# Loads of x in four pieces, issued between the stores of a tile

**Trace summary.** The page is one execution under the profiler, slowest core; times in us unless marked ns, Lnnn a source line. Parts: engine busy times, 40 slices in busy tenths (PEclk is TensorE's granted clock), DMA queues, the critical chain, the costliest instruction groups (busy, mean ns, idle before and its releaser), DMA issues.

```text
span 751.5 us, 10853 instructions
## 1 busy us (share of the span) xinstructions
PE 636.6 (85%) x3392; PEld 528.3 (70%) x3392; DVE 561.9 (75%) x837; ACT 315.2 (42%) x374; POOL 381.5 (51%) x336
## 2 busy tenths in 40 slices
PE   4666588979798997979799897979899797979993
PEld 3445477767687786868688686868778686868763
DVE  5999867768686786869587676868678686858773
ACT  6766533524344352434344343434334243434421
POOL 0333453735457373645556463545637364555645
PEclk9875699999899899989999999999989998999997
DMA  7586289999999999999999999999999999999998
GB/s 289 208 331 259 122 304 422 391 389 413 360 423 379 417 397 400 426 373 422 379 427 380 420 417 383 426 378 427 372 421 399 401 425 378 421 373 426 416 418 369
DMA packets 40624, 285.15 MB, mean 379 GB/s; under 512 B 4513, under 2 KB 4641, under 8 KB 37921
## 3 DMA queue, kind: packets, MB, share of 16 engines
q1 hardware_dynamic: 40608, 284.97, 94.5%
HBM read 24.90 MB, written 260.05 MB: 379 GB/s over the span
## 4 chain that ended last, share of the span: by engine, by line
PE 36%; DMA 27%; POOL 15%; DVE 10%; issue 4%; ACT 4%; SPq 2%; POOLq 0%; ACTq 0%; DVEq 0%
DMA y<-ring 27%; PE psum L297 17%; PE psum L299 16%; POOL ring L476 15%; DVE w_sb L424 6%; DVE ring L452 3%; PE psum L290 3%; ACT ring L379 3%; SPq L262 1%; DMA x_sb<-x 1%; DVE xl_t L439 1%; SPq L250 1%; ACT xh_t L408 0%; ACT w_sb L351 0%; ACT x_twice L365 0%
## 5 line engine op out<-in xcount | busy, mean ns | idle before, releaser
L297 PE MATMUL psum<-w_sb,xh_t 128*128 128x512 f32 (+7 forms) x1440 | 506.3, 368 | 92.2 <-DVE ring L452 75.2
L476 POOL TENSOR_TENSOR ring<-ring,x_sb 128x128 f32<-128x128 f32 (+8 forms) x330 | 380.8, 1179 | 363.8 <-ACT ring L379 363.4
L452 DVE TENSOR_TENSOR ring<-psum,x_sb 128x256 f32<-128x256 f32 (+4 forms) x694 | 439.7, 686 | 155.4 <-DMA y<-ring 143.2
L299 PE MATMUL psum<-w_sb,xl_t 128*128 128x512 f32 (+7 forms) x1440 | 471.9, 354 | 0.0
L297 PEld LDWEIGHTS psum<-w_sb,xh_t 128*128 128x128 f32 x1440 | 291.0, 202 | 165.4 <-DVE ring L452 99.3
L379 ACT COPY ring<-psum 128x1024 f32<-128x1024 f32 (+1 forms) x149 | 149.3, 1003 | 388.1 <-PE psum L299 237.3
L299 PEld LDWEIGHTS psum<-w_sb,xl_t 128*128 128x128 f32 x1440 | 291.6, 202 | 22.8
L439 DVE TENSOR_TENSOR xl_t<-psum,xh_t 128x1024 fp32r<-128x1024 f32 (+1 forms) x81 | 80.4, 993 | 20.2 <-ACT xh_t L408 19.7
L290 PE MATMUL psum<-ident,x_twice 128*128 128x128 f32 x512 | 73.6, 283 | 11.6 <-ACT x_twice L365 8.5
L408 ACT CAST xh_t<-psum 128x1024 fp32r<-128x1024 f32 (+1 forms) x81 | 67.9, 839 | 28.9 <-PE psum L290 28.6
L290 PEld LDWEIGHTS psum<-ident,x_twice 128*128 128x128 f32 x512 | 60.1, 146 | 23.8 <-issue 14.6
(11 more groups left out here) (1 smaller groups left out, 0.1 us busy)
## 6 DMA issues: line engine op xcount, KB each, us to landing
y<-ring SPq DMA_DIRECT2D x256, 992.0 KB, 5.7
x_sb<-x SPq DMA_DIRECT2D x15, 1024.0 KB, 8.1
w_raw<-w SPq DMA_DIRECT2D x5, 1024.0 KB, 7.6
w_raw<-w SPq DMA_DIRECT2D x1, 1536.0 KB, 11.1
w_raw<-w SPq DMA_DIRECT2D x2, 512.0 KB, 4.9
x_sb<-x SPq DMA_DIRECT2D x1, 896.0 KB, 5.9
w_raw_last<-w SPq DMA_DIRECT2D x1, 256.0 KB, 5.9
x_sb<-x SPq DMA_DIRECT2D x1, 128.0 KB, 2.6
```

The source lines that it names most:

```text
L297: nc.tensor.matmul(in_psum(slot, lo, hi), xh_t[:, LEFT[lo], :], w_sb[:, lo * D:hi * D], start=True, stop=False)
L299: last = nc.tensor.matmul(in_psum(slot, lo, hi), xl_t[:, LEFT[lo], :], w_sb[:, lo * D:hi * D], start=False, stop=True)
L452: last = nc.vector.tensor_tensor(in_ring(lo, hi), in_psum(n % SLOTS, lo, hi), right_factors((half + 1) % X_BUFS, lo, hi), ALU.mult)
L476: last = nc.gpsimd.tensor_tensor(in_ring(lo, hi), in_ring(lo, hi), right_factors((half + 1) % X_BUFS, lo, hi), ALU.mult)
```

**Old kernel.**

| | before |
|---|---|
| time, median of 3 runs | 753.92 us (751.74 to 756.5) |
| the profiled execution: its own time, its span | 751.74 us (the nearest of the three), 751.5 us |
| PE busy | 636.6 us (85%) |
| DVE busy | 561.9 us (75%) |
| ACT busy | 315.2 us (42%) |
| POOL busy | 381.5 us (51%) |
| DMA moved | 285.15 MB, mean 379 GB/s |
| DMA queue q1, share of 16 engines | 94.5% |
| chain of waits: PE / DMA / POOL / DVE | 36% / 27% / 15% / 10% |

**Task.**

```python
idx_i, idx_j = np.triu_indices(F, k=1)
vi = inputs[:, idx_i, :]
vj = inputs[:, idx_j, :]
vidots = jnp.einsum('bpd,pde->bpe', vi, W)
return vidots * vj
```

**Modification.** Every load of x from the third tile on is cut into four pieces of 8 fields (256 KB), each issued behind stores 1, 3, 5 and 7 (c = 0, 2, 4, 6) of the tile after the one that freed the buffer. The semaphore of a buffer rises by 16 for each piece, and ScalarE waits for all of them.

```diff
+X_PIECE_AFTER = (0, 2, 4, 6)
+X_PIECES = len(X_PIECE_AFTER)
+X_PIECE = F * D // X_PIECES
...
-            def stores(order, body, half):
+            def stores(order, body, half, tile_before=None):
...
                     sp.dma_start(y[body * 2 + (half + 1), c, :, :],
                                  in_ring(c * CHUNK, (c + 1) * CHUNK)).then_inc(stored[c % RING], 16)
+                    if tile_before is not None and c in X_PIECE_AFTER:
+                        load_x_piece(*tile_before, X_PIECE_AFTER.index(c))
...
-            def load_x(body, half):
+            def load_x_piece(body, half, piece):
 
                 buf = (half + 1) % X_BUFS
-                sp.dma_start(x_sb[:, buf, :], x[body * 2 + (half + 3), :, :]).then_inc(x_loaded[buf], 16)
+                lo, hi = piece * X_PIECE, (piece + 1) * X_PIECE
+                sp.dma_start(x_sb[:, buf, lo:hi], x[body * 2 + (half + 3), :, lo:hi]).then_inc(x_loaded[buf], 16)
...
             stores(FIRST, 0, -1)
-            load_x(0, -1)
-            with sp.Fori(0, BODIES - 1) as body:
-                for half in range(2):
-                    stores(STEADY, body, half)
-                    load_x(body, half)
-            stores(STEADY, BODIES - 1, 0)
-            load_x(BODIES - 1, 0)
-            stores(STEADY, BODIES - 1, 1)
+            stores(STEADY, 0, 0, tile_before=(0, -1))
+            stores(STEADY, 0, 1, tile_before=(0, 0))
+            with sp.Fori(1, BODIES) as body:
+                stores(STEADY, body, 0, tile_before=(body - 1, 1))
+                stores(STEADY, body, 1, tile_before=(body, 0))
...
-                    loaded_at = body * 16 + 16 * (1 + tile // 2)
+                    loaded_at = body * (16 * X_PIECES) + 16 * (1 + tile // 2 * X_PIECES)
```

**Effect.** Slower: a run takes 16.1% more time than it did.

The changed kernel takes 877.37 us (873.97 to 878.19, 4 runs), beside 753.67 us for the kernel before (4 runs). The ratio is 1.1614, 95% interval 1.1574 to 1.1654, so the change costs 123.7 us, or 8.8 us for each of the 14 tiles whose x is loaded in pieces.

What follows compares the result with a forecast made beforehand. The prediction took DMA to bound the steady tiles: 753.9 us, plus 84 us for a 6 us stop in each of 14 tiles, less 7 us from spreading the load, gives 831 us, range 790 to 868.

Steps and rivals of the forecast that it cites:

- DMA bounds the steady tiles, 43.3 us each: In 344 to 388 us DMA is busy the whole time at 404 GB/s; a tile takes about 43.3 us.
- The last piece is issued behind store 7 and lands some 7 us later: Store 7 goes out at 383.14 us; the last piece of x, one queue place later, lands near 390 us.
- ScalarE waits at place 14 of its list, PE at place 17 (the transposes), and store 8 can't go out: ScalarE stands ahead of its copy of fill 14; store 8 needs fills 14 and 15, so the queue empties once a tile.
- From the landing to store 8 takes some 5 us: Doubling of 1.05 us, copy of 1.01, GpSimd's multiply of 2.55 and issue of 0.4 lead to the next store, some 5 us.
- Some 2 us more until bytes flow; 5 to 7 us in all, "say 6": After store 8's issue, an estimated 2 us until bytes flow; 6 us on the path in each of 14 tiles, 84 us added.
- Half a microsecond a tile back from spreading, 7 us: Spreading the load of x saves 0 to 2 us a tile; half a microsecond a tile gives 7 us back.
- The other side, 719 us: Pieces between stores travel at 428 GB/s, saving up to 2.5 us a tile, 35 us in all; chance of faster 0.04.
- the ring: Part of the 719 us case: the ring that stores are sent from hides ScalarE's wait for x.

**Why the prediction was right in direction and too small.**

The main cause of the measured outcome: the last quarter of x goes out only behind store 7 of a tile, and ScalarE, which works in order, waits for all four quarters before it doubles the next tile's first 8 fields. GpSimd and VectorE finish the results in fills, and a store takes 31 of their pairs. The copy of fill 14 stands behind that doubling and fill 15 stands behind the transposes of the doubled fields on TensorE. Store 8 needs both, so nothing can be issued after the last quarter, and the queue runs dry for 8.8 us in each of 14 tiles: 123.7 us. With the pieces left as they are and each waited for by itself, the kernel took 750.0 us instead of 877.37.

- **DMA bounds the steady tiles, 43.3 us each.** Right: one tile is 43.07 us at a DMA share of 1.00.
- **The last piece is issued behind store 7 and lands some 7 us later.** Right: it is issued 0.5 us after store 7, and a piece lands 7.1 us after its issue (median).
- **ScalarE waits at place 14 of its list, PE at place 17 (the transposes), and store 8 can't go out.** Right: ScalarE waited 13.3 to 14.5 us once a tile and PE 12.0 to 13.3 us. With one whole load at the same place, uncut, the kernel took 872.17 us.
- **From the landing to store 8 takes some 5 us.** This step failed: it measured 6.67 us, in all 14 stops, as the forecast followed the wrong chain. That was one chain alone, doubling, copy of fill 14, and GpSimd's multiply, which ended 4.4 us after the landing. The chain that ends last is that of fill 15: doubling, eight transposes, the cast, VectorE's subtraction, and the product, which ends over 6.6 us after the landing. In it the transposes took 1.97 us, where eight such transposes took 1.03 to 1.04 us in the kernel before: PE had stood 12.09 us, and the clock granted to it in that stretch was 0.50, the lower level of 1.2 GHz.

The windows view of the changed kernel for the stretch of those transposes, and of the kernel before for eight that came without such a stand (the last three columns are clock, DMA share, GB/s):

```profile
445.07:447.04 1.97, 1.97 (x10) 1.97 (x10) 0.00 (x0) 0.86 (x1) 1.03 (x1) 0.50 0.00 0
```

```profile
381.39:382.42 1.03, 1.03 (x11) 1.03 (x10) 1.03 (x2) 0.61 (x1) 0.00 (x0) 1.00 0.99 416
```

By the Trainium skill, page "TensorE: Matmul & The Clock Gate", section "Part 1: The HAM clock gate (the 'warmup' mystery)", an idle array runs at 4/8 of its clock and a busy one at 8/8; these rows agree, with 0.50 and 1.00. The difference of the two rows, 0.9 us, is an estimate of what the low clock is worth in the 8.8 of a tile.

- **Some 2 us more until bytes flow; 5 to 7 us in all, "say 6".** The 2 us were close: with the thinning of the last packets the DMA engines stood 1.0 us ahead of the landing, bytes flowed 0.8 us after the issue, and some 0.3 us of standing is spread over the rest of the tile. But 5 + 2 is 7, and the forecast gave no reason to take 6; with the right chain it is 6.67 + 2.1 = 8.8. Over 14 tiles the term was 84 us and measured 124.
- **Half a microsecond a tile back from spreading, 7 us.** Hardly there in the changed kernel: the DMA engines worked 42.9 us in its tile and 43.07 us in the old one. In the kernel in which each piece is waited for by itself the gain was near this size, 0.63% (interval 0.44 to 0.82%), some 5 us; what it comes from wasn't tested.
- **The other side, 719 us.** Spreading saves no 2.5 us a tile. Its premise, read from the fall of the rate to 221 GB/s during the load, takes a lower rate for time that spreading gives back. But the pieces took the DMA engines as long as the whole load did (42.9 beside 43.07 us a tile), and spread pieces without the long wait brought 5 us in all and not 35. Nor did the ring hide the wait.

The measured time is 46 us above the forecast: some 23 us from the chain (14 times 1.67 us), 14 us from taking 6 for 7, and 7 us from the saving that was taken off; the rest, about 2 us, is the 2 us a tile that measured 2.1.

Left open: how much of the 0.63% comes from the spread of the load. In the kernel that took 750.0 us, VectorE's longest wait for a store fell from 4.7 to 2.3 us, and TensorE's mean granted clock was 0.967 instead of 0.920. Neither was tested alone.

**What to carry to other kernels.**

A load that is queued behind stores can't go out before the work that those stores wait for. So for each such load, take the last store ahead of it and the first instruction that waits for it, and count how many more stores can be issued that don't need what that instruction holds back. Here it was none, and the queue ran dry once a tile, cut or uncut; with three such stores the loss was 1.4 us a tile instead of 8.8. When a load is cut, cut its wait too: a wait for all the pieces is a wait for the last. When a stop is priced, follow each input of the first blocked store back to the landing and take the longest chain, with the in-order work that stands ahead of it on every engine, and an array that comes out of an idle stretch at half its clock.

**What the runs showed of the hardware that was not expected.**

The time that SP takes to issue a load went by its place far more than by its size. The tile view of x on SP's queue (min/median/max ns, first and last start) has the whole load of 1 MB in the kernel before, at the end of a tile:

```profile
L262 SPq DMA_DIRECT2D x_sb<-x x14: 354/355/426, 103.6 to 664.6; - x14
```

The same whole load behind store 7:

```profile
L268 SPq DMA_DIRECT2D x_sb<-x x14: 1025/1064/1492, 119.2 to 788.3; - x14
```

The pieces behind stores 1, 3, 5 and 7, and then four in a row at the end of a tile:

```profile
L268 SPq DMA_DIRECT2D x_sb<-x x56: 700/1298/1746, 105.8 to 798.4; - x56
```

```profile
L266 SPq DMA_DIRECT2D x_sb<-x x56: 332/414/1043, 104.2 to 667.3; - x56
```

A store that is issued close behind a load is slow too, beside a median of 0.33 us for all stores. SP's timeline of the changed kernel has these two, each right behind a piece:

```profile
473.00 1.03 SPq L253 DMA_DIRECT2D y<-ring  x1
...
478.01 0.93 SPq L253 DMA_DIRECT2D y<-ring  x1
```

Why an issue inside a tile takes three times as long isn't known from these runs. In the kernel that waited for each piece by itself, with 1.28 us to issue a piece, it cost nothing: 750.0 us.
